# Local attention stage: clamp as a pairwise maximum, new order of a step on all engines

## What was changed

The orders of the four engines' steps are changed. On TensorE the value projections move behind heads: `project_v(next, 0)` from before `project_out` to behind `shift_mid`, `project_v(next, 1)` to behind the fourth heads' transpose, and the second scores move behind `down`. On the other engines the operations are put in matching places; on GpSimd joins and normalisations alternate, and `tables` comes early. The clamp of the sums of squares is a reduction: the sums are written into every second element of `raw_sums`, whose other elements hold TINY, set once, and a maximum is taken over each pair. It is a step of its own, behind both sums of its half.

```diff
--- before.py
+++ after.py
@@ -1016,6 +1016,7 @@
     lb.kT = shelf.put("kT", [P, PAIRS, WIN + P])
     lb.qT = shelf.put("qT", [P, PAIRS, 4, HALF])
     lb.aT = shelf.put("aT", [P, PAIRS, P])
+    lb.raw_sums = shelf.put("raw_sums", [P, 2, HEADS, 2])
     lb.sums, lb.log, lb.guess, lb.guess2, lb.product = (
         shelf.put(n, [P, 2, HEADS]) for n in ("sums", "log", "guess", "guess2", "product"))
     lb.factor = shelf.put("factor", [P, 2, HEADS])
@@ -1321,33 +1322,33 @@
                 attend(this, 1)
             if whole(next):
                 project_qk(next, 3)
-            if unit(next):
-                project_v(next, 0)
             if unit(this):
                 project_out(this)
             if unit(next):
                 transpose_heads(next, 0)
+                transpose_heads(next, 1)
             if whole(this):
                 shift_mid(this)
             if unit(next):
-                transpose_heads(next, 1)
-                project_v(next, 1)
+                project_v(next, 0)
+                scores(next, 0)
+            if whole(this):
+                transpose_normed(this)
             if whole(next):
                 transpose_heads(next, 2)
-                transpose_heads(next, 3)
-            if whole(this):
-                transpose_normed(this)
-            if unit(next):
-                scores(next, 0)
             if whole(this):
                 gate_rows(this)
                 up_rows(this)
             if whole(next):
-                scores(next, 1)
+                transpose_heads(next, 3)
+            if unit(next):
+                project_v(next, 1)
             if whole(this):
                 down(this, 0)
                 down(this, 1)
                 down(this, 2)
+            if whole(next):
+                scores(next, 1)
             if unit(next + 1):
                 transpose_x(next + 1)
 
@@ -1472,29 +1473,27 @@
                 copy_probs(this, 1)
             if unit(next):
                 root_guess(next, 0)
+                keep_keys(next)
             if unit(this):
                 copy_attn(this, 0)
                 copy_attn(this, 1)
             if whole(next):
                 square(next, 3)
-            if unit(next):
-                copy_values(next, 0)
-                keep_keys(next)
-            if whole(next):
                 root_guess(next, 1)
-            if whole(this):
-                act.preload_act_table_set("gelu_and_others")
             if unit(next):
                 copy_head(next, 0)
                 copy_head(next, 1)
+            if whole(this):
+                act.preload_act_table_set("gelu_and_others")
+                copy_normed(this)
+            if unit(next):
+                copy_values(next, 0)
             if whole(next):
                 copy_head(next, 2)
             if whole(this):
-                copy_normed(this)
+                gelu(this)
             if whole(next):
                 copy_head(next, 3)
-            if whole(this):
-                gelu(this)
             if unit(next):
                 copy_values(next, 1)
             if whole(this):
@@ -1533,10 +1532,12 @@
             half = p // 2
             dve.wait_ge(squared, PIECES[n] + p + 1)
             cols = slice(8 * (p % 2), 8 * (p % 2) + 8)
-            dve.tensor_reduce(sums[:, half, cols], by_head(squares[:, p, :]), AX, ALU.add).then_inc(squares_summed, 1)
-            if p % 2 == 1:
-                dve.wait_ge(squares_summed, PIECES[n] + p + 1)
-                dve.tensor_scalar(sums[:, half], sums[:, half], TINY, None, ALU.max).then_inc(sums_ready, 1)
+            dve.tensor_reduce(lb.raw_sums[:, half, cols, 0], by_head(squares[:, p, :]), AX, ALU.add).then_inc(squares_summed, 1)
+
+        def clamp(n, half):
+
+            dve.wait_ge(squares_summed, PIECES[n] + 2 * half + 2)
+            dve.tensor_reduce(sums[:, half], lb.raw_sums[:, half], AX, ALU.max).then_inc(sums_ready, 1)
 
         def root(n, half):
 
@@ -1618,38 +1619,37 @@
             if unit(next):
                 rotate(next, 0)
                 sum_squares(next, 0)
+                sum_squares(next, 1)
+                clamp(next, 0)
                 rotate(next, 1)
-                sum_squares(next, 1)
+                root(next, 0)
             if whole(next):
                 rotate(next, 2)
-            if unit(next):
-                root(next, 0)
-            if whole(next):
                 sum_squares(next, 2)
                 sum_squares(next, 3)
-                rotate(next, 3)
+                clamp(next, 1)
             if unit(this):
                 new_mid(this)
             if whole(next):
+                rotate(next, 3)
                 root(next, 1)
             if whole(this):
                 ln_stats(this)
-            if whole(next):
-                normalise_last(next)
-            if whole(this):
                 ln_rows(this)
             if unit(next):
                 row_max(next, 0)
-                subtract_max(next, 0)
+            if whole(next):
+                normalise_last(next)
             if whole(this):
                 hidden(this, 0)
                 hidden(this, 1)
                 hidden(this, 2)
-            if whole(next):
-                row_max(next, 1)
+            if unit(next):
+                subtract_max(next, 0)
             if whole(this):
                 new_x(this)
             if whole(next):
+                row_max(next, 1)
                 subtract_max(next, 1)
             if unit(next):
                 invert(next, 0)
@@ -1714,19 +1714,20 @@
         def step(this, next):
             for g in groups(this) if unit(this) else ():
                 normalise_probs(this, g)
+            if unit(next + 1):
+                tables(next + 1)
             if unit(next):
                 join(next, 0)
+                normalise(next, 0)
                 join(next, 1)
-                normalise(next, 0)
                 normalise(next, 1)
             if whole(next):
                 join(next, 2)
-                join(next, 3)
-                normalise(next, 2)
             if whole(this):
                 ln_power(this)
-            if unit(next + 1):
-                tables(next + 1)
+            if whole(next):
+                normalise(next, 2)
+                join(next, 3)
 
         pool.wait_ge(setup_done, SET_UP)
         pool.wait_ge(small_loaded, 16 * N_SMALL)
@@ -1735,7 +1736,7 @@
             step(s, s + 1)
 
 
-SET_UP = 5
+SET_UP = 6
 
 
 def set_zeros(pool, lb):
@@ -1743,6 +1744,7 @@
     for buffer in (lb.xs, lb.kT, lb.qT, lb.aT):
         pool.memzero(buffer[:]).then_inc(lb.setup_done, 1)
     pool.memset(lb.hT[:, FC - 1, :], 1.0).then_inc(lb.setup_done, 1)
+    pool.memset(lb.raw_sums[:], TINY).then_inc(lb.setup_done, 1)
 
 
 def program(nc, w, out):
```

## The computation

```python
for i in range(6):                                  # 16 heads of 64, windows of 32
    # attn_layer(shift_tokens(x)) + x
    q, k, v = split(shift_tokens(x) @ Wqkv[i])
    q, k = l2norm(q) * q_scale[i], l2norm(k) * k_scale[i]     # t / max(norm(t), 1e-12)
    q, k = rotary(q), rotary(k)                     # t * cos * s + rotate_half(t) * sin * s
    sim = q @ k.T * 8, masked to the last 32 keys
    x = softmax(sim) @ v @ Wo[i] + x
    # ffn_layer(shift_tokens(x)) + x
    a, gate = split((layernorm(shift_tokens(x)) * g + b) @ W1[i] + b1[i])
    x = (a * gelu(gate)) @ W2[i] + b2[i] + x
```

## Baseline

| what | value |
|---|---|
| time, median of 2 runs | 414.28 us (413.64 to 414.92) |
| the profiled execution: its time, its span | 412.23 us, 410.4 us |
| spans of the 8 cores | 406.7 to 410.4 us |
| granted TensorE clock of the 8 cores | 0.873 to 0.884 |
| busy, share of the span | TensorE 83%, weight loads 59%, VectorE 68%, ScalarE 57%, GpSimd 45% |
| chain that ended last, by engine | PE 42%, DVE 28%, issue 11%, ACT 9%, POOL 7% |
| chain, by line | L1217 7%, L1175 6%, L1528 5%, L1536 5%, L1524 4%, L1545 3%, L1539 2%, L1712 2% |
| mean of one, in ns | GpSimd: join (L1692) 1271, normalise (L1700) 1055; VectorE: rotate (L1524, L1528) 682 and 678, sum of squares (L1536) 679; TensorE: a projection's matmul (L1175) 701 |

### Profiler output for the unedited kernel

One profiled execution on the slowest core, in us unless ns is written; L12 is line 12 of the kernel. 1 busy time (PEld: TensorE's weight loads), 2 busy tenths in 40 slices (PEclk: granted clock), 3 DMA queues, 4 the chain that ended last, 5 costly groups with the idle time before them and its releaser, 6 DMA issues.

```text
span 410.4 us, 9585 instructions; the slowest of 8 cores (406.7 to 410.4 us)
## 1 busy us (share of the span) xinstructions
PE 339.0 (83%) x3726; PEld 241.3 (59%) x3726; DVE 281.0 (68%) x613; ACT 234.2 (57%) x506; POOL 184.5 (45%) x194
## 2 busy tenths in 40 slices
PE   2986997785797998989998878888888988887674
PEld 2874583671455575757656656566566665665564
DVE  2356697835294877759687878969696978788502
ACT  1345612432354676667667677677767676767522
POOL 3545014634253644627356473727373654746100
PEclk9999887787677887888889999999999999999865
DMA  6755994000101001033100601042101501010100
GB/s 182 212 126 137 291 250 163 0 2 1 26 2 51 3 0 54 2 115 127 43 12 2 242 2 53 2 146 96 54 2 41 201 2 53 2 53 2 53 2 14
DMA packets 19380, 28.89 MB, mean 70 GB/s; under 512 B 6902, under 2 KB 14279, under 8 KB 18567
## 3 DMA queue, kind: packets, MB, share of 16 engines
q1 hardware_dynamic: 19247, 28.24, 23.1%
q10 hardware_dynamic: 88, 0.04, 0.0%
HBM read 21.59 MB, written 0.13 MB: 53 GB/s over the span
## 4 chain that ended last, share of the span: by engine, by line
PE 42%; DVE 28%; issue 11%; ACT 9%; POOL 7%; DMA 2%; SPq 0%; DVEq 0%; POOLq 0%; ACTq 0%
PE bank L1217 7%; PE bank L1175 6%; DVE turned L1528 5%; DVE sums L1536 5%; DVE kept L1524 4%; ACT squares L1404 3%; POOL heads L1700 3%; PE bank L1303 3%; PE bank L1288 3%; DVE product L1545 3%; PE bank L431 2%; PE bank L1295 2%; DVE xn_all L681 2%; POOL lnr L1712 2%; DVE sums L1539 2%
## 5 line engine op out<-in xcount | busy, mean ns | idle before, releaser
L1692 POOL TENSOR_TENSOR heads<-kept,turned 128x512 f32<-128x512 f32 x50 | 63.6, 1271 | 22.0 <-DVE turned L1528 21.2
L1175 PE MATMUL bank<-wqkv,xs 128*128 128x512 f32 x100 | 59.5, 701 | 12.9 <-ACT xs L1399 12.9
L1706 POOL TENSOR_TENSOR probs<-probs,rowinv 128x512 f32<-128x512 f32 x25 | 25.9, 1042 | 97.6 <-DVE rowinv L1576 97.6
L1700 POOL TENSOR_TENSOR heads<-heads,factor 128x512 f32<-128x512 f32 x38 | 39.6, 1055 | 26.1 <-DVE factor L1548 26.1
L1404 ACT ACTIVATE squares<-bank 128x512 f32<-128x512 f32 x50 | 30.0, 600 | 24.1 <-PE bank L1175 19.7
L1563 DVE TENSOR_REDUCE row_top<-bank 128x8 f32<-128x512 f32 x25 | 17.3, 692 | 37.2 <-PE bank L1217 37.2
L1524 DVE TENSOR_TENSOR kept<-bank,cos_l 128x512 f32<-128x512 f32 x50 | 34.1, 682 | 8.3 <-ACT squares L1404 8.3
L1199 PE MATMUL bank<-ident,heads 128*128 128x128 f32 x200 | 32.0, 296 | 8.1 <-POOL heads L1700 8.1
L1199 PEld LDWEIGHTS bank<-ident,heads 128*128 128x128 f32 x200 | 23.9, 151 | 21.1 <-POOL heads L1700 19.8
L1536 DVE TENSOR_REDUCE sums<-squares 128x8 f32<-128x512 f32 x50 | 33.9, 679 | 2.8 <-ACT squares L1404 2.1
L1261 PEld LDWEIGHTS bank<-wo,aT 128*128 128x128 f32 x208 | 27.6, 212 | 12.8 <-ACT aT L1443 11.1
(11 more groups left out here) (210 smaller groups left out, 732.3 us busy)
## 6 DMA issues: line engine op xcount, KB each, us to landing
wqkv<-in_L_ffn_Wqkv SPq DMA_DIRECT2D x6, 1536.0 KB, 8.2
v_win<-v_raw SPq DMA_DIRECT2D x13, 256.0 KB, 3.1
v_win<-v_raw SPq DMA_DIRECT2D x24, 128.0 KB, 3.1
w<-in_L_ffn_W SPq DMA_DIRECT2D x6, 341.0 KB, 8.5
w_ew<-in_L_ffn_ew SPq DMA_DIRECT2D x2, 512.0 KB, 5.3
w<-in_L_ffn_W SPq DMA_DIRECT2D x2, 384.0 KB
s_wk<-in_L_xattn_W_K SPq DMA_DIRECT2D x1, 512.0 KB, 6.4
s_wq<-in_L_xattn_W_Q SPq DMA_DIRECT2D x1, 512.0 KB, 7.9
```

The source lines that it names most:

```text
L1175: ins = pe.matmul(PIECE[p][:], xs[:, 0:P], wqkv[:, layer % 2, first:first + 512], start=True, stop=True)
L1692: pool.tensor_tensor(heads[:, p, :], kept[:, p, :], turned[:, p, :], ALU.add).then_inc(joined, 1)
L1700: pool.tensor_tensor(h, h, r, ALU.mult).then_inc(normed, 1)
```

## On the chip

The kernel now needs 4.5% less time.

| | before | changed |
|---|---|---|
| time, median | 414.88 us (10 runs) | 397.26 us (11 runs) |
| ratio changed to before | | 0.9549, 95% interval 0.9512 to 0.9587 |
| the profiled execution: its time, its span | 412.23 us, 410.4 us | 395.71 us, 393.9 us |
| one full step at a granted clock of 1.00 | 22.33 us (six steps) | 20.75 us (four steps; a fifth 20.87) |
| first to last transpose of x (12 steps) | 90.22 to 362.01: 271.8 us | 88.98 to 346.04: 257.1 us |

What follows compares the result with a forecast made beforehand. The prediction took the local stage as bound by TensorE's order of work plus its waits: about 21.5 us per step, 0.8 less, over 11 full steps plus something on two partial ones, 9 us; 405.0 us, range 398 to 413.

Steps and rivals of the forecast that it cites:

- TensorE's order with its waits bounds the stage, no engine alone: Local stage: a 22.34 us step is bound by TensorE's order of work plus its waits, not by one engine alone.
- The output projection starts about 0.5 us sooner, new rows come about 1.3 us sooner: TensorE in each local step: moving the first value projection behind the heads starts the output projection about 0.5 us sooner.
- The second product still waits: VectorE's product at the second root (L1545): still waits for GpSimd's joins after the change; before, a product took 1.21 us.
- The first product meets an idle GpSimd: VectorE's first root: with the clamp ahead of the second rotation, first factor about 1 us sooner, product meets idle GpSimd.
- The clamp and the product wait for GpSimd; as a reduction the clamp takes 0.2 us and gives back 0.55 twice a step: VectorE's clamp (L1539, 0.75 us) and product (L1545, 1.21 us) wait for GpSimd's joins; a reduction clamp avoids its wait.
- The durations shown, the power's among them: Local step: following the new orders once around with the durations shown gives about 21.5 us per step, 0.8 less.
- Values behind the heads fill the wait: TensorE: the first value projection, moved behind the heads, fills the 0.97 us wait for the new rows (mid).
- Against it: the last scores end the step: TensorE's step end: last scores now come last, so the second softmax group reaches the next step about 0.6 us later.
- Against it: the second value projection, about 1 us, ahead of the down projection: TensorE in each local step: the second value projection, about 1 us, now stands ahead of the down projection, a counter-effect.
- The other side, 424 us by a late fourth join: GpSimd's power, third normalisation, fourth join in one row: if 1.7 us later, steps grow 0.9 us; slower 0.06.

## Review

### Why the prediction missed: right direction, half the gain

The forecast was 405.0 us with 398 to 413 as range, 0.8 us a step; measured were 397.26 us and 1.58 us a step at full clock (22.33 to 20.75). The main cause of the gain is the new order, in which VectorE and GpSimd hold each other up less: with the new orders of all four engines and the old clamp the kernel took 397.73 us (ratio 0.9595) and a step 21.09 us. Short operations of VectorE (the clamp of the sums of squares, and product and factor, which end the inverse root) come in large part out of the time of GpSimd's joins, its sums of the two rotated parts of a piece; VectorE is free to make the new rows (mid) as soon as the output projection ends, and the layer norm's power goes ahead of GpSimd's long operations. With GpSimd's old order put back alone the kernel took 407.55 us (0.9841), with VectorE's old order up to the second root 404.50 us (0.9769), with TensorE's first value projection put back 400.77 us (0.9673). The clamp alone, as a reduction in the old order, gave 405.67 us (0.9796), so the two parts overlap: 2.0% and 4.05% apart, 4.5% together. What TensorE's and ScalarE's other moves carry was not tried apart.

In every kernel tried, 6.1 to 6.5 us pass from the start of the layer norm's rows to the next transpose of x, and what delays these rows lengthens the step. Starts in us behind x's transpose, in steps at a granted clock of 1.00 (mid is VectorE's operation that makes the new rows from the output projection):

| kernel | mid | layer norm's rows | step |
|---|---|---|---|
| before | 12.25 | 16.11 | 22.33 |
| before, clamp as a reduction | 11.12 | 15.15 | 21.38 |
| changed, clamp as it was | 10.85 | 14.62 | 21.09 |
| changed | 10.85 | 14.28 | 20.75 |
| changed, first value projection ahead again | 11.30 | 14.51 | 20.98 |
| changed, first two joins back | 11.42 | 14.61 | 21.09 |
| changed, VectorE's order back to the second root | 12.08 | 15.20 and 15.43 | 21.70 and 21.90 |
| changed, GpSimd's order back | 11.43 | 16.00 | 22.14 |

- *TensorE's order with its waits bounds the stage, no engine alone.* The traces fit this. TensorE's waits for mid and for the heads (the normalised queries and keys) shrank from 0.97 and 0.57 us to none and 0.23.
- *The output projection starts about 0.5 us sooner, new rows come about 1.3 us sooner.* This term of the sum failed by its size, and it holds nearly all that is missing. Counted from the first projection of the step, mid started at 11.07 us before and at 9.01 after, 2.06 sooner (1.71 in the one step of 20.87 us); the 0.76 us beyond the forecast are most of the 0.78 missing in each step. The output projection started at 8.00 before and at 6.92 after, 1.08 sooner. The value projection is half of this: put ahead again, the output projection starts 0.55 us later. The clamp is the other half: as a reduction in the old order it let the output projection start 0.53 us sooner. Before, ScalarE waited 1.86 us for the clamp (sums) and only behind it copied the attention's result (aT), which the output projection takes, as the lines below show. The rest, 0.98 us, is VectorE's: mid came 1.02 us behind the output projection's end before and 0.04 after, since both clamps are over sooner and the fourth rotation stands behind mid.

```profile
235.47 0.22 ACT L1410 ACTIVATE log<-sums 128x16 f32<-128x16 f32 x1 [1.86 <-DVE sums L1539]
...
236.09 1.05 ACT L1443 COPY aT<-bank 128x512 f32<-128x512 f32 x2
```

- *The second product still waits.* This step failed too, in size. The product at the second root waited 1.05 us before; in the changed kernel it waits 0.2 us (0.38 to 0.40 us in five of the last seven steps) or not at all (0.17 us, with the join just over). The new order brings GpSimd's third join forward, and the clamp as a reduction brings it 0.35 us further: with the old clamp in the new order the product took 0.73 us. So this wait is a matter of some tenths of a us between two engines. With a rotation of 1.2 us moved into it, and the power 0.45 us shorter, the stretch from mid to the layer norm's rows shrank by 0.43 us.
- *The first product meets an idle GpSimd.* Right: 0.17 us, with GpSimd idle for 1.0 us around it. The first factor is found 1.08 us sooner behind x's transpose (8.80 us, now 7.72).
- *The clamp and the product wait for GpSimd; as a reduction the clamp takes 0.2 us and gives back 0.55 twice a step.* Right in mechanism and size: 186 to 189 ns in all 25 clamps, where the least before was 746. In the old order this gave 0.95 us of the 1.1 in each step. In the new order it gives only 0.34: the clamp's delay no longer reaches mid, where VectorE waits for the output projection, and reaches the layer norm only by the later third join. The Trainium skill, "SBUF — State Buffer", section "Who interferes with whom", says that a reduction never contends on this chip, while a `tensor_scalar` that can use both ports can contend with GpSimd, and a VectorE instruction with two SBUF inputs does so with a GpSimd instruction that reads SBUF. The traces agree: reductions over squares had a mean of 679 ns before and 677 after, also beside a running join.
- *The durations shown, the power's among them.* The prediction followed the new orders with the durations of the trace before, where the power took 1.00 us. That number held a wait of its own: VectorE's last normalisation ran beside it until 243.68, and the power ended at 244.09. Without that it takes 0.55 us.
- *Values behind the heads fill the wait.* The direction is right, its weight in the whole was smaller than I took it for: with the first value projection put back alone the kernel still took 400.77 us (0.9673), with a step of 20.98 us. It cost 0.23 us a step and not the 0.55 that the output projection lost, because the second product's wait went away.
- *Against it: the last scores end the step.* It happened: the first rotation starts 3.63 us behind x's transpose where it was 2.96, and TensorE waits 1.51 us for xs, the shifted input rows, instead of 0.85. These 0.66 us are near the 0.6 foreseen.
- *Against it: the second value projection, about 1 us, ahead of the down projection.* From the layer norm's rows to the next transpose the step grew by 0.25 us only.
- *The other side, 424 us by a late fourth join.* It did not come: the fourth heads' transpose starts within 0.1 us of VectorE's last normalisation and behind a full run of up-projections, and the third heads' transpose waits 0.23 us.

So the step changed by +0.66 up to the first projection, -2.06 from there to mid, -0.43 from mid to the layer norm's rows and +0.25 behind them: -1.58 us. In the forecast of -0.8 stood +0.6 and -1.3; the remainder was not split up there. Of the 14.7 us that the twelve steps gained in the profiled executions, 1.97 lie in the first two, partial ones (39.6 us together, 41.6 before), 5.85 in the next four, at lower granted clock in both kernels (21.3 to 23.8 us after, 23.2 to 24.9 before), and 6.91 in the last six. What the first six gained was only measured, not explained. The Trainium skill, "SBUF — State Buffer", section "Who interferes with whom", adds that the order of issue decides which of the two blocks; the traces show both sides: VectorE's product held for 1.05 us by a join, and GpSimd's power held for 0.45 us by a VectorE normalisation.

### What to carry to other kernels

Before summing rows into a new schedule, look at each row's least and greatest duration and at what runs beside it on the other engine: a 16-column operation of 0.75 us, or a 1-column power of 1.0 us, is in large part a wait and not a cost. Such a wait can be removed by another operation (2.0% here, with the clamp alone) or by an order that brings the operation to where the other engine is idle (4.05% here, with all that the new orders did besides), and the two overlap (4.5% together), so their gains must not be added. Where two engines hold each other up, their orders are one design: GpSimd's old order put back alone lost 2.9 points, VectorE's up to the second root 2.2. Follow one gain as far as the operation that ends the stage's chain: 0.45 us lost at the new rows cost 0.23 us a step, because a wait behind them shrank by the rest. And look at more than one step of a trace: of the last seven steps of the changed kernel two show no wait of the second product, five a wait of 0.2 us.

### What the runs showed of the hardware that was not expected

- Two short VectorE operations in a row can each wait for another GpSimd operation: in the kernel with the new clamp alone, product (128x16) took 0.43 us instead of 0.17, up to the end of the first of two back-to-back joins, and factor (128x16) 1.12 us instead of 0.18, up to the end of the second.
- In the kernel before, a `tensor_scalar` on 128x1 (L1586) took 0.15 us at 242.49 while GpSimd's normalisation ran from 242.09 to 243.13; the same kind of operation on 128x16, the clamp, was held in all 25 cases. The reciprocal on 128x8 took 202 to 204 ns in all cases, also beside GpSimd.
- A step can lose more to the clock than the change gains: in the profiled execution of the changed kernel one step took 23.21 us at a mean granted clock of 0.93, between steps of 20.75 at 1.00. The windows of that step (stretch; length, busy time of PE, PEld, DVE, ACT, POOL; granted clock, DMA share, GB/s):

```profile
268.00:270.00 2.00, 0.96 (x22) 0.73 (x23) 1.89 (x6) 0.37 (x1) 1.45 (x2) 1.00 0.14 55
270.00:272.00 2.00, 2.00 (x8) 1.25 (x7) 0.51 (x2) 1.30 (x3) 1.86 (x3) 0.51 0.09 12
272.00:274.00 2.00, 2.00 (x13) 2.00 (x13) 0.65 (x2) 0.65 (x3) 1.23 (x2) 0.64 0.00 0
274.00:276.00 2.00, 2.00 (x15) 1.43 (x13) 1.77 (x6) 1.44 (x3) 0.00 (x0) 1.00 0.00 0
```

The granted clock fell to about half, the lower of its two levels (1.2 GHz), for some 3 us, behind a stretch in which TensorE was busy for 0.96 of 2 us; the output projection then took 3.17 us instead of 2.05. Three of the six other kernels had such a dip in the same step (the clamp alone, GpSimd's order back, the first two joins back): it took 2.4 to 4.6 us more than its neighbours. Why it fell in this step and not in the others was not tried.
